# Fast-weight scan of a decoder layer: the product of key rows and negative sums moves from VectorE to GpSimd

## What was changed

The instruction that writes `krs` leaves DVE's order and enters POOL's. For an even slot POOL does it after that slot's `pq`; for an odd slot it does it in the next (even) slot's round, after `decays` and `rated` of that next slot and ahead of its `pq`. Operands and arithmetic stay.

```diff
             for s in range(SLOTS + 1):
                 if learns(s):
                     decays(s)
                     rated(s)
+                if s % 2 == 0 and learns(s - 1):
+                    summed_keys(s - 1)
                 if exists(s):
                     probabilities(s)
+                if s % 2 == 0 and learns(s):
+                    summed_keys(s)
```

```diff
+            def summed_keys(s):
+                r = s % 2
+                pool.wait_ge(sum_set, s + 1)
+                pool.wait_ge(kv_scaled, s + 1)
+                wait(pool, g_mm, s - 1)
+                pool.tensor_tensor(krs[:, r, :, :, :].rearrange("p g s f -> p (g s) f"),
+                                   kvtok[:, r, 0, :, :, :].rearrange("p g s f -> p (g s) f"),
+                                   neg_sum[:, :].unsqueeze(2).broadcast_to([P, 4, 64]), ALU.mult).then_inc(krs_set, 1)
...
                 dve.tensor_reduce(neg_sum[:, :], pa[:, r, :, :, :].rearrange("p g s f -> p (g s) f"), AX.X, ALU.add,
                                   negate=True).then_inc(sum_set, 1)
-                dve.wait_ge(sum_set, s + 1)
-                dve.wait_ge(kv_scaled, s + 1)
-                dve.tensor_tensor(krs[:, r, :, :, :].rearrange("p g s f -> p (g s) f"),
-                                  kvtok[:, r, 0, :, :, :].rearrange("p g s f -> p (g s) f"),
-                                  neg_sum[:, :].unsqueeze(2).broadcast_to([P, 4, 64]), ALU.mult).then_inc(krs_set, 1)
```

## What the kernel has to compute

```python
def step(carry, xs):
    W_in, W_out = carry
    qi, ki, vi, li, lo, wi, wo = xs
    p_q = softmax(einsum('bnhd,bDhd->bnhD', qi, W_in), axis=1)
    o = einsum('bnhD,bDhd->bnhd', p_q, W_out)
    p = softmax(einsum('bnhd,bDhd->bnhD', ki, W_in), axis=1)
    grad_out = einsum('bnhD,bnhd->bDhd', -p, vi)
    a = einsum('bDhd,bnhd->bnhD', W_out, vi)
    s = sum(p * a, axis=-1, keepdims=True)
    g_z = -(p * a - p * s)
    grad_in = einsum('bnhd,bnhD->bDhd', ki, g_z)
    W_in = wi[:, None, :, None] * W_in - li[:, None, :, None] * grad_in
    W_out = wo[:, None, :, None] * W_out - lo[:, None, :, None] * grad_out
    return (W_in, W_out), o
```

## Baseline

| | before |
|---|---|
| time, median of 3 | 1068.01 us |
| profiled execution's own time | 1067.42 us |
| its span, slowest core | 1065.6 us |
| spans of the 8 cores | 1049.0 to 1065.6 us |
| PE busy | 905.3 us (85%) |
| DVE busy | 606.0 us (57%) |
| ACT busy | 345.4 us (32%) |
| POOL busy | 371.9 us (35%) |

### Profiler output for the unedited kernel

The page is one execution under the profiler, slowest core; times in us unless marked ns, Lnnn a source line. Parts: engine busy times, 40 slices in busy tenths (PEclk is TensorE's granted clock), DMA queues, the critical chain, the costliest instruction groups (busy, mean ns, idle before and its releaser), DMA issues. The chain is left out here.

```text
span 1065.6 us, 15396 instructions; the slowest of 8 cores (1049.0 to 1065.6 us)
## 1 busy us (share of the span) xinstructions
PE 905.3 (85%) x6060; PEld 492.4 (46%) x6060; DVE 606.0 (57%) x959; ACT 345.4 (32%) x607; POOL 371.9 (35%) x212
## 2 busy tenths in 40 slices
PE   4999996788888767599889888988944895999997
PEld 3777884555555334355334333333213542444443
DVE  7334104887887064365667777677112609887761
ACT  2332222343333003004445445445622133323221
POOL 4022103445454044203355456445742102442120
PEclk9999998899999898799889899898977896999999
DMA  7011006300001233607204206000009639999901
GB/s 212 20 60 40 21 1 187 113 22 22 22 22 42 70 118 112 145 1 179 61 2 88 48 7 129 12 2 12 11 24 275 238 133 303 339 349 341 367 31 40
DMA packets 32360, 112.39 MB, mean 105 GB/s; under 512 B 7520, under 2 KB 9952, under 8 KB 30240
## 3 DMA queue, kind: packets, MB, share of 16 engines
q1 hardware_dynamic: 32288, 111.40, 34.0%
HBM read 97.63 MB, written 13.76 MB: 105 GB/s over the span
## 5 line engine op out<-in xcount | busy, mean ns | idle before, releaser
L1060 DVE TENSOR_REDUCE c_neg_max<-c_ps_max 128x1 f32<-128x1024 f32 x128 | 154.3, 1218 | 86.6 <-PE c_ps_max L1237 86.4
L1171 ACT ACTIVATE c_pt<-c_ps_s 128x512 f32<-128x512 f32 x256 | 139.1, 595 | 136.1 <-PE c_ps_s L1214 133.3
L1000 POOL TENSOR_TENSOR c_pt_pair<-c_pt 128x2048 f32<-128x2048 f32 x32 | 146.1, 4566 | 105.8 <-ACT c_pt L1171 105.8
L1679 PE MATMUL f_bank<-xnt,f_w 128*128 128x512 f32 x256 | 115.0, 604 | 10.6 <-DVE f_w L1616 10.6
L1214 PE MATMUL c_ps_s<-c_qs,c_ks 100*128 100x512 f32 x256 | 105.5, 476 | 3.9 <-ACT c_pt L1171 3.0
L1237 PE MATMUL c_ps_max<-c_ks,c_qs 98*128 98x512 f32 x256 | 89.0, 443 | 16.5 <-DMA c_ks<-k_lo 14.2
L1214 PEld LDWEIGHTS c_ps_s<-c_qs,c_ks 100*128 100x128 f32 x256 | 42.6, 196 | 112.0 <-ACT c_pt L1171 92.0
L1679 PEld LDWEIGHTS f_bank<-xnt,f_w 128*128 128x128 f32 x256 | 49.6, 194 | 73.0 <-issue 72.3
L295 PE MATMUL t_bank<-t_xnt_hi,t_w_hi 128*128 128x512 f32 x192 | 77.0, 401 | 3.6 <-DVE kq L241 2.1
L295 PE MATMUL t_bank<-t_xnt_lo,t_w_hi 128*128 128x512 f32 x192 | 76.4, 398 | 0.0
L295 PE MATMUL t_bank<-t_xnt_hi,t_w_lo 128*128 128x512 f32 x192 | 76.3, 397 | 0.0
(11 more groups left out here) (197 smaller groups left out, 1473.8 us busy)
## 6 DMA issues: line engine op xcount, KB each, us to landing
early<-in_tw SPq DMA_DIRECT2D x9, 3456.0 KB, 34.3
f_tw_s<-in_tw SPq DMA_DIRECT2D x7, 3456.0 KB, 37.0
t_stage<-in_wqkv SPq DMA_DIRECT2D x12, 512.0 KB, 4.2
c_ks<-k_hi SPq DMA_DIRECT2D x8, 512.0 KB, 9.8
c_qs<-q_hi SPq DMA_DIRECT2D x6, 512.0 KB, 10.4
t_xin<-in_x SPq DMA_DIRECT2D x4, 512.0 KB, 7.5
a_xs<-in_x SPq DMA_DIRECT2D x8, 256.0 KB, 2.8
a_wo_s<-in_wo SPq DMA_DIRECT2D x8, 256.0 KB, 7.2
```

What stands on the lines that cost most here:

```text
L1000: pool.tensor_tensor(pt_pair[:, n % 2, :, :], pt[:, (i - 1) % 4, :, :], pt[:, i % 4, :, :], ALU.add).then_inc(pair_set, 1)
L1060: dve.tensor_reduce(neg_max[:, u:u + 1], ps_max[u % 2][:, :, :].rearrange("p t n -> p (t n)"), AX.X, ALU.max, negate=True).then_inc(c_max, 1)
L1171: act.activation(pt[:, i % 4, h, :], ps_s[h % 2][:, :], ACT.Exp, scale=SCALE).then_inc(exp_set, 1)
L1679: i = pe.matmul(bank[4 + GPB * (f % 2) + h][:, :], w[:, f % SPLIT, t * P:(t + 1) * P], xnt[:, t, h * GT:(h + 1) * GT], start=t == 0, stop= ...
```

## Timing with the edit

Run time went up by 2.1%.

The kernel took 1090.6 us (median of 4 runs, 1088.82 to 1092.65) against 1068.4 us for the kernel before on the same chip: ratio 1.0209, 95% interval 1.0188 to 1.0230. It became 22.2 us slower.

A forecast was written before the change was run, and what follows sets the result against it. The scan was taken as bound by a chain of hand-overs, mid-turn by PE's own order. Twelve turns at 1.7 us (20.4), 2 us for the first two and 0.7 us for even slots sum to +23 us: 1091 us, range 1083 to 1098.

The forecast's parts named there:

- The main cause: Odd slot: POOL does the next slot's rated first, after ACT's copy, so krs comes late and its matmuls wait 1.7 us longer.
- The moment of krs: Odd slot: krs ready near 287.45 us, after neg_sum at 285.05 and rated until 286.71.
- The 0.7: Time in us taken for POOL's krs product, between 812 ns for a same-size product and 0.52, half of rated.
- PE's fixed order: Middle of a turn: projection matmuls and transposes of pk move by as much as the krs matmuls, 1.7 us.
- The even slots: krs directly follows its sum; POOL some 0.3 us slower, mostly hidden behind DVE's scores: about 0.05 us each, 0.7 us together.
- The term of 2 us for the first two turns: First two turns of the scan: PE had more slack there, so 1 us each, 2 us.
- the last twelve turns: Turns with projections: each loses the odd slot's 1.7 us wait, 12 x 1.7 = 20.4 us.
- DVE's saving: DVE saves 0.42 us a slot, but in the odd slot then waits for the later gradients and PE's next scores.
- the low 1.7 us: Odd slot: the matmuls that read krs wait 1.7 us longer than before, in each turn with projections.

## Review

### Why the prediction was right, and where it missed

**The main cause was forecast and is shown.** The prediction said that the odd slot's krs (the key rows times the negative sums) would come late because POOL must first do rated of the next slot (its key and value rows times the rates), which itself waits for a copy by ACT, and that PE would stand ahead of the matmuls that read krs. In the trace after, neg_sum is done, POOL sits until ACT's copy lands, does rated for 1.04 us, then krs, and PE waits 1.57 us. With krs put ahead of rated, everything else as in the change, the kernel took 1068.12 us, 1.0024 times the kernel before, where the change took 1.0209 times: nearly the whole 22.2 us is the place of krs in POOL's order. What remains in that order, some 2 us, is the most that POOL's slower product accounts for.

**The moment of krs was nearly exact.** Forecast: 2.40 us after the end of neg_sum, the product's other input (285.05 to 287.45). Measured: 2.42 us (244.48 to 246.90). The duration in it was taken as 0.7 us and was 0.79: 0.61 alone, and 0.18 more where it meets DVE's pk, the product of the softmax that PE transposes next. The 0.7 was chosen between two rows, without that meeting, so that its nearness is in part luck.

**PE's fixed order carried the delay, as forecast.** The prediction let the projection matmuls and the transposes of pk, which follow in PE's order, move by the whole wait. A turn became 1.80 us longer (11.92 to 13.72, 10.97 to 12.77); forecast were 1.7 us. With the projection matmuls placed ahead of the wait and krs as late as in the change, the ratio fell from 1.0209 to 1.0071.

**The even slots cost next to nothing, as forecast.** The forecast was 0.05 us each, 0.7 us in all. With the even slots' product alone on POOL the ratio was 1.0000 (0.9986 to 1.0013); with the odd slots' alone 1.0242.

**What missed: two terms of the sum and one reason.**
- The term of 2 us for the first two turns (1 us each) did not show: on core 6 those two turns together took 24.1 us before and 24.0 us after, and over the eight cores the mean rose by 0.5 us, amid a scatter from 22 to 27 us. In the first of the two PE's matmuls did not wait for krs on five of the eight cores; in the second they waited 0.87 to 1.59 us on all. The granted clock of these two turns lay between 0.59 and 1.00 both before and after, so what the wait alone cost there stays open.
- The clock was not in the sum. In the turns with one projection matmul behind the odd slot's gradients, PE's hole of 1.5 us, the wait for krs, was sometimes followed by the 1.2 GHz level (granted clock 0.50 for 2.8 us), and such a turn took 14.25 us instead of 12.77, 1.5 us more. Counting from the fourth turn there were 15 of them on seven of the eight cores, up to three on a core. From the fourth turn on there are none before the change, none with krs ahead of rated, and none with projections filling the hole, so they come from the wait. For the last twelve turns the forecast was 20.4 us (12 x 1.7). They grew by 21.4 us on core 6, which had no slow turn from the fourth on, and by 26.5 us on core 5, where three slow turns make up 4.4 us. That the forecast of 1091 us came so near to 1090.6 is luck to that extent: the 2 us that did not show and the low 1.7 us stand against the clock's cost.
- DVE's saving (krs no longer in its order) was said to be lost in the odd slot because DVE would then wait for the later gradients and for PE. That wait is there (1.17 us ahead of the update of the state), but the saving was gone before it. DVE's next sums started 0.34 us after the start of neg_sum instead of 0.79, but its pk then took 1.08 us instead of 0.62 and ended 1.95 us after neg_sum, against 1.94 before. It meets rated on POOL: in one turn of each kernel pk ended 0.28 us after rated both before (286.99 and 286.71) and after (246.43 and 246.15), however early it had started. The rows of the kernel before:

```profile
285.42 0.68 DVE L502 TENSOR_REDUCE a_zsum<-a_zs 128x8 f32<-128x512 f32 x1
...
286.37 0.62 DVE L508 TENSOR_TENSOR a_pk<-a_zs,a_zinv 128x256 f32<-128x256 f32 x1
```

This is also most of why DVE's busy time fell so little. On the mean of the eight cores it fell by 5.0 us: 12.7 us of krs were gone, the 30 pk took 6.2 us more (15.0 to 21.2), and 1.5 us are not traced. The Trainium skill, "SBUF — State Buffer", section "Who interferes with whom", says that a DVE instruction with two SBUF inputs contends with a GpSimd instruction that reads SBUF, that the ports they share are an exclusive lock, and that issue order decides who blocks. The trace agrees in the main: every pk that started while rated ran, 120 before and 118 after on the eight cores, ended 0.27 to 0.29 us after it. But that remainder is less than the 0.42 us that pk takes alone.

### What to carry to other kernels

Work that is handed to an idle engine is ready when that engine's order reaches it, not when its own inputs are. POOL was idle for 2.3 us at the right time here, but the instruction ahead was waiting for a later input, so the idle time could not be used; with krs set ahead of that instruction, the same work cost 0.24% instead of 2.1%. When an operand comes late to an engine that runs in order, look for independent work that can stand ahead of its wait, and expect of a hole on TensorE that it may cost more than its length: here some of the 1.5 us holes were followed by the lower clock and cost another 1.5 us.

### What the runs showed of the hardware that was not expected

- A product of 128x256 f32 elements, one operand broadcast, took some 613 ns on POOL alone and 425 ns on DVE alone. Where POOL's krs started while DVE's pk ran, krs took 0.79 us and ended 0.46 to 0.49 us after pk; where POOL's rated was running, pk took up to 1.11 us.
- PE held full clock (1.00 granted) through some of the 1.5 us holes and not through others. All the slow turns from the fourth on are turns with one projection matmul behind the hole. The Trainium skill, "TensorE: Matmul & The Clock Gate", section "What's actually happening", says that the array runs at 1.2 or 2.4 GHz by how busy it has been; the 0.50 and 1.00 of the granted clock agree. Where a core had two or three slow turns, they lay exactly four turns (some 54.5 us) apart, in the change and with the odd slots alone on POOL, so they do not fall at random. Why one hole lowers the clock and the next does not stays open.
